# Windowed attention in a fused block: who copies the transposed probabilities, in which order, and what the transposes wait for

### What is the reference?

```python
scores = jnp.einsum('bnqe,bnke->bnqk', q, k_cat) * scale
scores = jnp.where(mask_cat[None, None], scores, NEG_INF)
attn = jax.nn.softmax(scores, axis=-1)
o = jnp.einsum('bnqk,bnke->bnqe', attn, v_cat)
o = o.transpose(0, 2, 1, 3).reshape(n, h, w, nh * e)
return o @ out_w.T + out_b
...
x = x + _L0_conv_ref(_ln_c(x), ...)
t = t + _L0_ffn_ref(_ln_t(t), ...)
```

### What was edited?

Before, ScalarE copied the second half of every batch and the first half of every third, behind the exponentials of the next batch, and VectorE the other first halves. Now ScalarE copies the first half of every batch, and the second half of every third, ahead of the exponentials of the next batch; VectorE copies the other second halves, at the same place in its order, behind the minima of the next batch. The transposes of a batch wait for the first half's copy ahead of their first pair, and for the second half's ahead of their second pair, instead of for both ahead of each. On VectorE the row statistics are cut into three parts with other work between them, on a semaphore of their own.

```diff
--- before.py
+++ after.py
@@ -245,6 +245,7 @@
         b_oT = sem("b_oT")
         b_Pps = sem("b_Pps")
         b_x2 = sem("b_x2")
+        b_bn = sem("b_bn")
         b_var = sem("b_var")
         b_pow = sem("b_pow")
         b_xn2 = sem("b_xn2")
@@ -325,10 +326,13 @@
 
             return 2 * r + b if b < 2 else (8, 10, 9, 11)[r]
 
-        def copies_by(batch):
-
-            on_dve = batch + 1 - (batch + 3) // 3
-            return on_dve, 2 * (batch + 1) - on_dve
+        def act_copies(batch):
+
+            return batch + (batch + 2) // 3
+
+        def dve_copies(batch):
+
+            return batch - (batch + 2) // 3
 
         block = ctx.enter_context(nc.Block())
 
@@ -714,12 +718,12 @@
                 nc.scalar.copy(xn2T[:, m % 3, :, :], ps[0:96, 7, 0:256]).then_inc(b_xT, 1)
 
             for turn in range(NBATCH + 3):
+                if 1 <= turn <= NBATCH:
+                    probsT_out(turn - 1, 0)
+                    if (turn - 1) % 3 == 0:
+                        probsT_out(turn - 1, 1)
                 if turn < NBATCH:
                     exps(turn)
-                if 1 <= turn <= NBATCH:
-                    if (turn - 1) % 3 == 0:
-                        probsT_out(turn - 1, 0)
-                    probsT_out(turn - 1, 1)
                 if turn % 3 == 2 and 0 <= turn // 3 - 3 < NT:
                     xn2T_out(turn // 3 - 3)
 
@@ -856,10 +860,10 @@
                                                    nmax[:, batch % 2, r:r + 1]).then_inc(b_nm, 1)
 
             def probsT_out(batch):
-                dve.wait_ge(b_T, 2 * batch + 1)
+                dve.wait_ge(b_T, 2 * batch + 2)
                 if batch >= 2:
                     dve.wait_ge(b_V, 4 * batch - 4)
-                nc.vector.tensor_copy(probsT[0:CHUNK[1], batch % 2, 0, :], ps[0:CHUNK[1], 4, :]).then_inc(b_TcD, 1)
+                nc.vector.tensor_copy(probsT[0:CHUNK[1], batch % 2, 1, :], ps[0:CHUNK[1], 5, :]).then_inc(b_TcD, 1)
 
             def o_turn(m):
 
@@ -898,6 +902,20 @@
                 step(nc.vector.bn_stats(b_st[:, :], x2[:, m % 3, :]))
                 dve.sem_inc(passed_dve, 1)
                 step(nc.vector.bn_aggr(b_mv[:, :], b_st[:, :]))
+                nc.vector.tensor_scalar(b_ve[:, :], b_mv[:, 1:2], 1e-5, None, ALU.add).then_inc(b_var, 1)
+
+            def stats_of_rows(m):
+                dve.wait_ge(b_x2, m + 1)
+                if m:
+                    dve.wait_ge(b_xn2, 2 * m)
+                nc.vector.bn_stats(b_st[:, :], x2[:, m % 3, :]).then_inc(b_bn, 1)
+
+            def mean_of_rows(m):
+                dve.wait_ge(b_bn, 2 * m + 1)
+                nc.vector.bn_aggr(b_mv[:, :], b_st[:, :]).then_inc(b_bn, 1)
+
+            def variance_of_rows(m):
+                dve.wait_ge(b_bn, 2 * m + 2)
                 nc.vector.tensor_scalar(b_ve[:, :], b_mv[:, 1:2], 1e-5, None, ALU.add).then_inc(b_var, 1)
 
             def logits_out(m):
@@ -916,11 +934,15 @@
                     add_x(t - 2)
                 if k == 1:
                     if 0 <= t - 2 < NT:
-                        row_stats(t - 2)
+                        stats_of_rows(t - 2)
                     if 0 <= t - 1 < NT:
                         o_turn(t - 1)
+                    if 0 <= t - 2 < NT:
+                        mean_of_rows(t - 2)
                     if 0 <= t - 4 < NT:
                         logits_out(t - 4)
+                    if 0 <= t - 2 < NT:
+                        variance_of_rows(t - 2)
                     if 0 <= t - 1 < NT:
                         o_sums(t - 1)
                 if k == 2 and 0 <= t - 1 < NT:
@@ -1190,10 +1212,11 @@
             def probs_T(batch):
                 for r in range(4):
                     pe.wait_ge(b_exp, 4 * batch + r + 1)
-                    if batch and r % 2 == 0:
-                        on_dve, on_act = copies_by(batch - 1)
-                        pe.wait_ge(b_TcD, on_dve)
-                        pe.wait_ge(b_TcA, on_act)
+                    if batch and r == 0:
+                        pe.wait_ge(b_TcA, act_copies(batch - 1) + 1)
+                    if batch and r == 2:
+                        pe.wait_ge(b_TcA, act_copies(batch))
+                        pe.wait_ge(b_TcD, dve_copies(batch))
                     at0 = 0
                     for k in range(2):
                         col = 256 * (r % 2) + 128 * k
@@ -1210,9 +1233,8 @@
                     pe.wait_ge(b_oraw, m)
                     if m >= 4:
                         pe.wait_ge(b_lg, m - 3)
-                on_dve, on_act = copies_by(batch)
-                pe.wait_ge(b_TcD, on_dve)
-                pe.wait_ge(b_TcA, on_act)
+                pe.wait_ge(b_TcA, act_copies(batch + 1))
+                pe.wait_ge(b_TcD, dve_copies(batch + 1))
                 for p in range(2):
                     for k in range(2):
                         for r in range(4):
```

### What did one profiled run look like?

The page is one execution under the profiler, slowest core; times in us unless marked ns, Lnnn a source line. Parts: engine busy times, 40 slices in busy tenths (PEclk is TensorE's granted clock), DMA queues, the critical chain, the costliest instruction groups (busy, mean ns, idle before and its releaser), DMA issues. The chain is left out here.

```text
span 1147.3 us, 32676 instructions
## 1 busy us (share of the span) xinstructions
PE 1058.1 (92%) x12184; PEld 849.5 (74%) x12184; DVE 505.0 (44%) x1826; ACT 437.6 (38%) x974; POOL 487.8 (43%) x746
## 2 busy tenths in 40 slices
PE   6897999999999999899999999999999999999990
PEld 4664666666666666567766677999999999899990
DVE  5665888878887855642222222222222222222220
ACT  2776777777777742111111111222222222222210
POOL 2112445554555530046666000454555545555541
PEclk9998999999999999999999999999999999999995
DMA  4644333334333331112224224787888878788844
GB/s 113 205 161 133 93 121 123 120 116 122 123 120 116 123 99 42 35 35 64 70 84 125 70 63 165 198 221 214 222 227 223 214 217 233 209 219 217 221 117 137
DMA packets 110703, 164.39 MB, mean 143 GB/s; under 512 B 14576, under 2 KB 83848, under 8 KB 110360
## 3 DMA queue, kind: packets, MB, share of 16 engines
q1 hardware_dynamic: 90232, 141.97, 39.1%
q0 software_dynamic: 19056, 20.14, 10.6%
q10 hardware_dynamic: 1264, 0.22, 0.1%
HBM read 130.42 MB, written 35.34 MB: 144 GB/s over the span
## 5 line engine op out<-in xcount | busy, mean ns | idle before, releaser
L623 POOL DMA_INDIRECT acc_dram<-ys,lists x87 | 137.6, 1582 | 260.1 <-DVE ys L1071 114.2
L701 ACT ACTIVATE probs<-probs,nmax 128x212 f32<-128x212 f32 x432 | 168.4, 460 | 74.6 <-DVE nmax L854 70.3
L1064 DVE TENSOR_TENSOR m_h<-m_sg,ps 128x512 f32<-128x512 f32 x87 | 59.8, 688 | 289.4 <-ACT m_sg L744 289.4
L1376 PE MATMUL ps<-xa,w13r 128*128 128x128 f32 x1392 | 169.7, 275 | 0.3 <-ACT xa L738 0.3
L1376 PEld LDWEIGHTS ps<-xa,w13r 128*128 128x128 f32 x1392 | 162.3, 192 | 0.5 <-issue 0.5
L1281 PE MATMUL ps<-c_x,sw13a_sb 64*128 64x384 f32 x768 | 145.1, 488 | 4.5 <-DVE s_h L1019 4.5
L854 DVE CUSTOM_DVE_ANT_0 probs<-ps,bmask 128x212 f32<-128x212 f32 x432 | 137.8, 375 | 21.3 <-PE ps L1187 17.2
L1200 PE MATMUL ps<-ident_sb,probs 128*98 128x128 f32 x864 | 115.6, 277 | 27.3 <-ACT probsT L708 27.0
L1200 PEld LDWEIGHTS ps<-ident_sb,probs 128*98 128x98 f32 x864 | 91.1, 132 | 64.2 <-issue 39.3
L731 ACT ACTIVATE s_sg<-ps 128x384 f32<-128x384 f32 x96 | 47.1, 491 | 237.0 <-PE ps L1281 232.5
L1392 PE MATMUL ps<-w_sb,m_h 128*128 x696 | 136.4, 339 | 0.0
(11 more groups left out here) (137 smaller groups left out, 1276.4 us busy)
## 6 DMA issues: line engine op xcount, KB each, us to landing
w13r<-in_w13a SPq DMA_DIRECT2D x87, 512.0 KB
w13r<-in_w13b SPq DMA_DIRECT2D x87, 256.0 KB
vst<-v_dram SPq DMA_DIRECT2D x144, 147.0 KB
v_dram<-a_v SPq DMA_DIRECT2D x12, 576.0 KB, 3.1
w_sb<-in_w SPq DMA_DIRECT2D x8, 768.0 KB, 5.9
xn_dram<-xn SPq DMA_DIRECT2D x36, 128.0 KB
a_x<-in_x SPq DMA_DIRECT2D x12, 288.0 KB, 3.6
x_p<-in_x SPq DMA_DIRECT2D x36, 96.0 KB
```

Source lines behind the costliest of these rows:

```text
L623: nc.gpsimd.indirect_dma_start(acc_dram, bass.IndirectOffsetOnAxis(ap=lists[:, j, 0:1], axis=0), ys[:, j % V8, :], None, compute_op=ALU.ad ...
L701: nc.scalar.activation(here, here, ACT.Exp, bias=nmax[:, batch % 2, r:r + 1], scale=-1.0).then_inc(b_exp, 1)
L1376: mm(ps[:, g + k, 128 * f:128 * (f + 1)], w13r[:, j % RING, k, 128 * f:128 * (f + 1)], xa[:, j % 2, 0:128], start=f == 0, stop=False, skip ...
```

### How fast was the old version?

| | |
|---|---|
| time, median of 3 runs | 1150.9 us (1149.7 to 1158.84) |
| profiled execution | 1149.13 us, span 1147.3 us |
| TensorE busy, whole span | 1058.1 us (92%) |
| VectorE busy, whole span | 505.0 us (44%) |
| ScalarE busy, whole span | 437.6 us (38%) |
| GpSimd busy, whole span | 487.8 us (43%) |
| granted TensorE clock, mean | 0.984 |
| exponentials, x432 | 168.4 us, 460 ns each |
| minima on VectorE, x432 | 137.8 us, 375 ns each |
| transposes of probabilities on TensorE, x864 | 115.6 us |
| ScalarE copy of a transposed half, x144 | 78.3 us, 567 ns each |

### What was predicted before the run?

TensorE was taken to bound the attention: 0.73 us of gaps in each of 36 tiles is 26 us, 4 to 5 us comes back, so 1150 less 22 is 1128 us, range 1122 to 1142.

### Faster or slower?

The kernel now needs 1.5% less time.

The changed kernel took 1131.55 us (median; 1125.09 to 1136.14, four runs) beside 1150.59 us (1149.7 to 1158.84, four runs): 0.9846 of the time, 95% interval 0.9806 to 0.9886. The profiled execution took 1129.43 us with a span of 1127.6 us, 19.7 us less than before.

The account below looks back on a forecast made before the run.

Parts of the forecast that it names:

- Which engine is the limit: In the attention, TensorE just stays the limit without slack: a turn is limited to 2.15 us, transposes stand 2.19 apart without gap.
- The gaps: TensorE's idle time ahead of transposes, waiting for ScalarE's copy, goes: 0.73 us per tile, 26 us in 36 tiles.
- What comes back: At the last pair of transposes in each tile, 0.1 to 0.15 us returns as waiting, 4 to 5 us in all.
- The cut statistics: On VectorE, aggregate and variance (0.18 and 0.15 us) behind a waiting transpose delay the third batch's minima 0.3 us, mostly hidden.
- Nothing behind the attention changes: The kernel's stages after the attention were expected to keep their time, adding nothing to the 22 us gain.
- The strongest way to the slower side: VectorE, over 80% busy, is the true pace behind ScalarE; gaps stay, 0.3 us per tile is added 36 times: 1161 us.

### Why was the prediction right in the attention, and where its parts were off?

**Main cause.** The kernel went from 1150.59 to 1131.55 us because TensorE, which sets the pace of the attention, no longer stands still for one copy. Before the change it waited twice in each tile of 128 queries, 24.4 us in 290 us, for ScalarE's copy of the transposed probabilities, which stood behind four exponentials (1.56 us) and ahead of the next transposes. The change cuts this chain in two ways, and either would do for most of it: with only the copies moved ahead of the exponentials the attention took 14.0 us less, with only the single waits (the first pair of transposes not waiting for the second half) 15.5 us less. The two overlap; the whole change, in which the two engines also swap halves, gives 22.8 us, and put back to both waits ahead of each pair it gives 18.1 us. A tile goes from 8.8 to 8.14 us with the whole change, to 8.41 with the moved copies alone, 8.35 with the single waits alone and 8.30 with both waits put back, and TensorE's busy time in 100 us goes from 91.69 to 100.00. How much of the gain is the swap's own was not separated.

The Trainium skill, in "Perfetto Trace Analysis", section "Optimization Strategy", says that consistent bubbles on the engine that should be saturated can mean too little SBUF or PSUM for the next tile. This case's trace has such bubbles, 0.40 and 0.33 us in each tile; here they went with the same two banks, by order and waits alone, and whether a further pair of banks would have done as well was not tried.

**Which engine is the limit: right.** The prediction took TensorE as the pace, and expected that ScalarE could make its copy ahead of the exponentials without holding TensorE up. ScalarE's idle time ahead of the exponentials fell from 74.6 to 4.6 us, and 47.3 us now stand ahead of its copies, where it waits for TensorE.

**The gaps: right that they all go, a little undersized.** The prediction summed the listed idle times, 0.73 us a tile. From start to start the two gaps cost 0.80 us: scores were followed by their transposes after 1.01 and 0.95 us instead of 0.55, and these transposes then took 0.03 us less each.

**What comes back: right in size, wrong in place and cause.** The prediction expected 0.10 to 0.15 us a tile at the last pair of transposes, held by the exponentials. It was 0.15 us, and elsewhere: the scores of the first batch of the next tile grew from 0.61 to 0.77 us, and their transposes begin 0.70 us after them instead of 0.55. These scores overwrite, head by head, the ones that VectorE's minima have still to read. The exponentials held nothing: they ended at 228.75, and the last transposes, three quarters of the way into the group begun at 228.33, were due at 229.12. The size that came out right is therefore luck. The net, 0.65 us a tile against 0.58 to 0.63, and 22.8 us in the attention against 22, is right since both terms were nearly right.

**The cut statistics: mis-sized, and not hidden.** The prediction put the delay of the minima at 0.3 us, as 0.18 and 0.15 us of work moved behind a wait, and held it mostly hidden under ScalarE's copy. In the changed kernel the two instructions overlap with their neighbours on VectorE: they start at 226.16 and 226.33 with another between them at 226.22. The time from the output transpose to the minima grew by 0.13 us only (0.76 to 0.89). It was hidden for ScalarE, which was still copying (226.71 to 227.30), but not for TensorE's scores: with the statistics in one piece the tile took 8.07 us, not 8.14. So this part of the change costs 0.07 us a tile, half of the 0.15 us that came back: 2.5 us over 36 tiles by that (the attention showed 1.6, by one trace of each). The other half stays with the statistics in one piece, and what it takes to remove it was not tried.

**Nothing behind the attention changes: wrong by 3.6 us in the traces, for a reason that stays open.** In the profiled executions the whole went down by 19.7 us where 22 were forecast, and the attention by 22.8. The difference is behind it: the shared and routed experts, whose code is the same, took 701.5 instead of 697.9 us. That is two moves against each other, 6.0 us more in the shared expert and the routing and 2.4 less in the routed experts. TensorE's timeline in the first of them, after, has stalls that no other engine explains, of which the execution before has none:

```profile
534.28 2.36 PE L1303 MATMUL ps<-c_x,sw13a_sb 64*128 64x384 f32 x12 [0.23 <-PE ps L1308]
579.40 1.56 PE L1303 MATMUL ps<-c_x,sw13a_sb 64*128 64x384 f32 x8 [0.56 <-PE ps L1308]
582.77 0.92 PE L1303 MATMUL ps<-c_x,sw13a_sb 64*128 64x384 f32 x4 [1.17 <-issue]
609.71 1.56 PE L1303 MATMUL ps<-c_x,sw13a_sb 64*128 64x384 f32 x8 [1.05 <-issue]
```

In the four varied kernels the shared and routed experts took 698.9 us (single waits alone), 700.0 (both waits), 701.4 (statistics in one piece) and 699.0 (moved copies alone). In all four the shared expert and the routing took 3.4 to 5.9 us more than before and the routed experts 2.4 less. Why such stalls came in all five and not in the one execution before that was profiled stays open; with one trace of each kernel it can be the change of phase between transfers and products, or chance. It is not shown that the change causes them. Nor do they account for the 3.5 us between the forecast of 1128 and the median of 1131.55: the whole times of the changed kernel vary by 11 us among themselves, and 1128 lies among them.

**The strongest way to the slower side,** VectorE as the true pace behind ScalarE, did not come as it was feared: VectorE was busy 83.48 of 100 us, no transposes waited for it, and the time did not rise. But VectorE is what TensorE waits for next: the 0.15 us a tile that are left stand in a group of scores that counts as busy and that waits, head by head, for its minima; half of it went when the minima came 0.13 us sooner behind the output transpose.

### What carries over to other kernels?

Where the engine that sets the pace waits at the same place in every turn, look at what its releaser did just before: here a copy stood behind 1.56 us of other work, though its source was complete 0.86 us before that work ended and the engine had been idle for 0.49 us ahead of it. Two cures overlap, an earlier place in the order and a wait cut to the piece that is needed first, so their gains (14.0 and 15.5 us here) must not be added; together, and with the halves swapped so that the engine copies the half that is ready first, they gave 22.8. Measure a gap from start to start against the same step where nothing delays it: here the listed idle times gave 0.73 us a tile and the starts 0.80, and a group that was stretched by 0.15 us showed no idle time at all. Once the gaps are gone, the limit sits so close to other chains that 0.13 us of small instructions put ahead of the minima costs 0.07 us a tile: read from start to start what instructions between a wait and the next critical one cost, and don't add up their durations.

### What did the runs show of the hardware that was not expected?

Two VectorE instructions (0.14 and 0.15 us where they stand now, 0.18 and 0.15 before), put in between others behind a wait, lengthened the stretch by 0.13 us, not by the sum of 0.29. With the same code for what lies behind the attention, TensorE's stretch from the shared expert's first product to the last routed one varied from 697.9 to 701.5 us over six traces. In five of them there are stalls of up to 3.35 us that the profile puts down to no engine of the kernel, and in each of the five one of 0.9 us or more falls into the same few products, those at 627.8 to 631.1 us in the kernel before, which has none there. The longest one, with the statistics in one piece:

```profile
607.81 1.96 PE L1299 MATMUL ps<-c_x,sw13a_sb 64*128 64x384 f32 x8 [3.35 <-remote]
```
